# Moving the next quad's first score products in front of the transposed maxima and denominators, and one more maximum unit in front of the middle value products

## The chip, the cores and the metric

The kernel runs on the 8 cores of one Trainium2 chip. Each core computes 256 tokens of one of the two sequences, with no exchange between cores. The metric is the device time of the slowest core in microseconds; the median of 3 runs of the kernel before is 125.98 us (125.81 to 125.98).

## The reference

One transformer layer over x of shape 2 x 1024 x 128 in float32, in two halves:

```
x = x + layernorm(attention(layernorm(x)))
x = x + layernorm(feed_forward(layernorm(x)))
```

The attention has 16 heads of 64 columns. Keys and values are one and the same matrix of 64 columns, shared by all heads, with one null row in front of it; the mask is causal; `softmax(q k^T) k` per head is joined and multiplied with Wout. The feed-forward part is a mixture of 8 experts with 352 hidden units each, two experts per token by a softmax gate, and a shared expert with 192 units; every expert is `silu(x w1) * (x w3)` times w2.

## The kernel before, in words

**Tiling.** A core holds every fourth token of its sequence, 256 in all, and all 1024 keys. The 16 heads go in 4 quads of 4 heads. Within a quad the queries are 1024 columns: 8 groups of 32 tokens, each with 4 heads. Float32 accuracy comes from splitting operands into a high and a low part, so that most products are made as high times high and the rest; `q_split` holds the high queries and, under them, their low part, `q_hi` the high queries again and, in 8 rows, the rows of maxima.

**Maxima.** The softmax subtracts a row maximum, found a quad ahead of its use. `maximum_unit` (line 795) multiplies a group of queries with the keys they see, in 14 units per quad of 130 to 512 columns, into one of the three banks of `misc`. VectorE reads each unit (`maxima`, lines 1194 and 1198), then takes the whole maxima per group (`whole_maxima`, line 1205, into `m_all`). `turn_maxima` (line 803) transposes them on TensorE into a `misc` bank, and `spread_rows` (line 1219, two halves) writes them as rows into `q_hi`. The low score products (line 842) read those rows, so they subtract the maximum; they wait for `rows_ready`. The high score products (line 838) don't need them.

**Banks.** `uses` lists every use of `misc` in the order in which TensorE makes them: maximum units, query products (`queries`, line 780, with ScalarE's high part at line 580 and VectorE's low part at line 1183), transposed maxima and denominators. `take` makes a use wait until the one three places before it has been read: a unit for VectorE's reading, query products for VectorE's low part (`q_low`), transposed maxima for the rows, denominators for their transposition.

**Steps.** A quad is a list of steps: quads 1 and 2 have five each (key tiles 0; 1, 7; 2, 6; 3, 5; 4), quads 0 and 3 have six. In all 22 steps, 0 to 21; quad 1 opens with step 6, quad 2 with step 11, quad 3 with step 16. `score(s)` makes the scores of step s into `scores`; in the first step of a quad all high products come first, then all low ones. ScalarE takes the exponential (lines 663 and 670), GpSimd adds up the exponentials for the denominators (line 420), and `weigh(s)` (line 894, and 901 for the edge keys) multiplies the exponentials with the values. `denominators(q)` (line 809) turns the sums of quad q into a `misc` bank at the end of quad q + 1; VectorE takes their reciprocals (`normalize`, lines 1227 to 1243).

**Order.** The order of TensorE's work is written by hand. The main loop goes over the steps: at step s it makes the scores of s + 1, then what `FILL` lists for the place of s in its quad (maximum units, query products, denominators, transposed maxima, each for another quad), with `weigh` of the steps that `WEIGH_AT` names in between: in quads 1 and 2 that is step 0 at place 0, steps 1 and 2 (the middle ones) at place 2, steps 3 and 4 at place 4. VectorE reads in the order of `FILL` too, except that it takes a quad's denominators last. SyncE moves each quad's queries from `q_split` to `q_hi` by one DMA. After the last quad come the projection, two layer norms, the gate, and the feed-forward part, in which GpSimd scales the hidden units (line 546).

Of the kernel before, what the change touches and what calls it, by code (L numbers as in the profile page):

```python
# [61 lines left out]
def sandwich_layer(nc, x_own, x_keys, wq, wide_f, wide_b, wout, w_up, sw2, w2, select, out):  # L62
# [11 lines left out]
    QUADS = HEADS // QH  # L74
# [27 lines left out]
    steps, place, start = [], [], []  # L102
# [8 lines left out]
    S, NPB, QB = len(steps), 3, 3  # L111
# [3 lines left out]
    WEIGH_AT = [(0,), (), (1, 2), (), (3, 4)]  # L115
    BLOCK_STEPS = 2
# [13 lines left out]
    def edge_groups(s):  # L130

        q = steps[s][0]
        if s == start[q + 1] - 1:
            return (KB // 2, KB) if q == QUADS - 1 else (0, KB)
        return (0, KB // 2) if s == LQ + BLOCK_STEPS - 1 else None
# [16 lines left out]
    for g in range(KB):  # L152
        seen = P * (g + 1) + 2
        n = -(-seen // CH)
# [12 lines left out]

    WARM = (16, 3, 3, 8)
    WARM_LOADED, WARM_UNITS = (0, 4, 8), (4, 7, 8)
    FILL = {0: ["max"] * 4, 1: ["max"] * 4 + ["q"], 2: ["max"] * 5, 3: ["max", "den", "mt"], 4: []}  # L170

    def fill_of(q):
        if q == QUADS - 1:
            return {0: [("den", q - 1, 0)]}
        made, count = {}, 0
        for pos, kinds in (FILL if q else FIRST_FILL).items():
            made[pos] = []
# [33 lines left out]
    with ExitStack() as ctx:  # L211
# [133 lines left out]
        def step_cols(s):  # L345
            return scores[:, s % 2, :, :].rearrange("p b n -> p (b n)")
# [410 lines left out]
        def _(pe):  # L757
            def take(use):

                n = use_no[use]  # L760
                if n >= MB:
                    kind, q, i = uses[n - MB]
                    if kind == "q":
                        pe.wait_ge(q_low, 2 * (q + 1))
                    elif kind == "max":
                        pe.wait_ge(unit_max, U * q + i + 1)
                    elif kind == "mt":
                        pe.wait_ge(rows_ready, 2 * q + i + 1)
                    else:
                        pe.wait_ge(den_turned, q + 1)  # L770
                return misc[:, n % MB, :]
# [38 lines left out]
                                   start=True, stop=True, skip_group_check=True)  # L810
                mm.then_inc(den_filled, 1)

            def score(s):
                q, parts = steps[s]
                par, pos = q % 2, place[s]
                if pos == 0:

                    pe.wait_ge(q_low, 2 * (q + 1))
                if q == 0 and pos in (0, BLOCK_STEPS):
                    pe.wait_ge(q_copied, 1 if pos == 0 else 2)  # L820
                if s >= 2:

                    pe.wait_ge(probs_ready, s - 1)
                    if edge_groups(s - 2):
                        pe.wait_ge(edge_ready, edges_after[s - 2])

                at, made = 0, []
                for kb, t0, t1 in parts:

                    end, col, masked = at + QH * (t1 - t0), QH * t0, t0 == GQ * kb  # L830
                    while at < end:
                        n = min(end, (at // CH + 1) * CH) - at

                        made.append((kb, step_cols(s)[:, at:at + n], slice(col, col + n), masked, at % CH == 0))
                        at, col, masked = at + n, col + n, False

                def high(kb, dst, cols, masked, first):
                    pe.matmul(dst, k_hi[:, kb * P:(kb + 1) * P], q_split[:, q % QB, cols], start=first, stop=False,  # L838
                              skip_group_check=True)

                def low(kb, dst, cols, masked, first):
                    return pe.matmul(dst, k_lo[:, kb * P:(kb + 1) * P], q_hi[:, par, cols], start=False, stop=True,  # L842
                                     skip_group_check=True)

                second = any(t1 > P for _, _, t1 in parts)
                if pos == 0 or s in (BLOCK_STEPS, LQ + BLOCK_STEPS):

                    for part in made:
                        high(*part)
                    if q == 0:  # L850
                        pe.wait_ge(kv_low, 1 if pos == 0 else 2)
                    else:
                        pe.wait_ge(q_moved[q - 1], 16)
                    for part in made:

                        pe.wait_ge(rows_ready, 2 * q + (2 if part[2].stop > COLS // 2 else 1))
                        mm = low(*part)
                else:
                    if pos == 1:
                        pe.wait_ge(rows_ready, 2 * q + (2 if second else 1))  # L860
                    for part in made:
                        high(*part)
                        mm = low(*part)
                for _, dst, _, masked, _ in made:
                    if masked:
                        mm = pe.matmul(dst[:, 0:P], identb, maskt, start=False, stop=True, skip_group_check=True)  # L866
                if edge_groups(s):
                    e0, e1 = (QH * g for g in edge_groups(s))
                    dst, last = step_cols(s)[0:KB, at:at + e1 - e0], slice(GQ * e0 + GQ - 1, GQ * e1, GQ)
                    pe.matmul(dst, k_hi[:, P:N + 1:P], q_split[:, q % QB, last], start=True, stop=False)  # L870
                    pe.matmul(dst, k_lo[:, P:N + 1:P], q_hi[:, par, last], start=False, stop=True)
                    mm = pe.matmul(dst, identb[0:KB, 0:KB], maske[0:KB, e0:e1], start=False, stop=True,
                                   skip_group_check=True)
                mm.then_inc(scores_ready, 1)
# [5 lines left out]
            def weigh(s):  # L880
                q, parts = steps[s]
                pe.wait_ge(probs_ready, s + 1)
                if place[s] == 0 and q:

                    pe.wait_ge(o_copied, q)
                bank = o_ps[:]
                if s >= LQ + BLOCK_STEPS:
                    bank = take(("o", q, 1)) if s == LQ + BLOCK_STEPS else O_LAST
                off = 0
                for kb, t0, t1 in parts:  # L890
                    w, dst = QH * (t1 - t0), slice(QH // 2 * t0, QH // 2 * t1)
                    src = probs[:, step_no[s] % NPB, off:off + w] if kb else psums[:, q % 2, QH * t0:QH * t1]
                    for odd in range(2):
                        mm = pe.matmul(bank[odd * DH:(odd + 1) * DH, dst], v_sb[:, kb, :], parity_of(src, odd),  # L894
                                       start=kb == 0 and (t0 == 0 or q == QUADS - 1), stop=False, skip_group_check=True)
                    off += w if kb else 0
                if edge_groups(s):
                    pe.wait_ge(edge_ready, edges_after[s])
                    g0, g1 = edge_groups(s)
                    for odd in range(2):  # L900
                        mm = pe.matmul(bank[odd * DH:(odd + 1) * DH, P // 2 * g0 + GQ - 1:P // 2 * g1:GQ], v_edge[:],
                                       edge_of(q, g0, g1, odd), start=False, stop=False, skip_group_check=True)
                mm.then_inc(av_done, 1)
# [113 lines left out]
            def make(q, pos, part):  # L1017
                for kind, of, i in fill_of(q).get(pos, [])[part]:
                    if kind == "q":
                        queries(of)  # L1020
                    elif kind == "max":
                        maximum_unit(of, i)
                    elif kind == "mt":
                        turn_maxima(of)
                    else:
                        denominators(of)

            for s, (q, _) in enumerate(steps):
                pos, last = place[s], s == start[q + 1] - 1
                if last:  # L1030

                    make(q, pos, slice(None))
                if s + 1 < S and s + 1 >= BLOCK_STEPS:
                    score(s + 1)
                if not last:
                    make(q, pos, slice(0, 2))
                for n in WEIGH_AT[pos] if 0 < q < QUADS - 1 else (pos,):
                    if BLOCK_STEPS <= start[q] + n < S - 1:
                        weigh(start[q] + n)
                if not last:  # L1040
                    make(q, pos, slice(2, None))
                if s == LQ + BLOCK_STEPS:
                    denominators_of_block(0).then_inc(den_filled, 1)

                    take(("proj", QUADS - 1, 0))
                    pe.wait_ge(wout_centered, 1)
                    pe.wait_ge(o_done, QUADS - 1)
                    project(0, range(PAIRS - 2))
# [463 lines left out]
```

## Time and profile before

| | |
|---|---|
| median of 3 runs | 125.98 us |
| the profiled execution's own time | 125.95 us |
| its span on the slowest core (core 0) | 124.2 us |
| spans of the 8 cores | 122.7 to 124.2 us |
| mean granted TensorE clock of the cores | 0.988 to 1.000 of full speed |
| busy: TensorE matmul, VectorE, ScalarE, GpSimd | 93%, 73%, 62%, 64% of the span |

The span goes from the first to the last instruction of a core; the time of a run has a little more around it. In the timelines PE is TensorE's matmuls, PEld its weight loads, DVE VectorE, ACT ScalarE and POOL GpSimd. Matmuls overlap, and their ends are modelled, so their starts say more than their durations. L842 is line 842 of the kernel before.

### The profile page before, as it was taken

Reading aid. Unit: us, or ns where it says so; the run is one execution under the profiler, and the core shown is the slowest. Engines: PE = TensorE matmul, PEld = TensorE weight load, DVE = VectorE, ACT = ScalarE, POOL = GpSimd, SP = SyncE. Lnnn points to the kernel's source line nnn. Section 1 sums busy time; section 2 is a strip of 40 time slices with the busy share of each in tenths; the row PEclk is TensorE's granted clock in tenths of the full one; section 3 lists DMA queues with packets and bytes.
Section 4 is the critical chain, followed back from the end, with each engine's and each line's share of the span. In section 5 each row is a group of like instructions: output and inputs, shape, how many; then the busy total and the mean of one; then the engine's idle time right before and its main releaser. Section 6 shows DMA issues by size and latency. Waiting matters only on the chain.

```text
span 124.2 us, 2357 instructions; the slowest of 8 cores (122.7 to 124.2 us)
## 1 busy us (share of the span) xinstructions
PE 116.0 (93%) x795; PEld 83.2 (67%) x795; DVE 90.8 (73%) x251; ACT 77.4 (62%) x166; POOL 80.0 (64%) x82
## 2 busy tenths in 40 slices
PE   6998999999999999999999999999899999999960
PEld 2345667676846666276564566788499999988940
DVE  5586498887869668755757994685558498999923
ACT  4047895838498573059564633275857999965681
POOL 7012980698999999945899257087270899957700
PEclk9999999999999999999999999999999999999997
DMA  3899999147122250400000000000000000000001
GB/s 86 182 241 304 236 339 360 70 123 186 24 39 90 35 176 0 87 0 5 0 0 0 0 0 5 3 0 0 0 5 0 0 0 0 5 3 0 0 0 42
DMA packets 4463, 8.21 MB, mean 66 GB/s; under 512 B 412, under 2 KB 3676, under 8 KB 4324
## 3 DMA queue, kind: packets, MB, share of 16 engines
q1 hardware_dynamic: 4452, 8.07, 24.1%
q8 instruction: 6, 0.10, 0.4%
q14 instruction: 5, 0.04, 0.1%
HBM read 7.15 MB, written 0.13 MB: 59 GB/s over the span
## 4 chain that ended last, share of the span: by engine, by line
PE 70%; POOL 12%; issue 6%; DVE 5%; ACT 4%; POOLq 1%; DVEq 0%
PE o_ps L894 12%; POOL probs L546 12%; PE misc L795 10%; PE misc L951 8%; PE scores L842 8%; PE scores L838 7%; PE scores L1104 4%; PE misc L894 3%; PE misc L809 2%; PE misc L780 2%; PE scores L951 2%; DVE q_hi L1219 2%; PE misc L942 2%; PE scores L866 2%; PE misc L803 1%
## 5 line engine op out<-in xcount | busy, mean ns | idle before, releaser
L420 POOL TENSOR_TENSOR psums<-psums,probs 128x512 f32<-128x512 f32 (+6 forms) x27 | 30.0, 1110 | 9.2 <-issue 3.4
L670 ACT ACTIVATE probs<-scores 128x512 f32<-128x512 f32 (+3 forms) x20 | 15.3, 768 | 14.7 <-PE scores L866 7.3
L546 POOL TENSOR_TENSOR probs<-probs,comb_wide 128x256 f32<-128x256 f32 x22 | 18.5, 876 | 6.6 <-ACT comb_wide L741 4.5
L1194 DVE CUSTOM_DVE_ANT_0 misc<-misc,wideb_sb 128x258 f32<-128x258 f32 (+2 forms) x32 | 14.6, 471 | 8.0 <-PE misc L795 7.9
L481 POOL TENSOR_TENSOR wu_lo<-wu_raw,wu_hi 128x752 fp32r<-128x752 f32 x8 | 14.3, 1796 | 3.4 <-ACT wu_hi L585 3.4
L838 PE MATMUL scores<-q_split,keys_both 128*128 128x512 f32 (+3 forms) x48 | 15.9, 363 | 0.0
L1410 DVE TENSOR_TENSOR q_split<-probs,q_hi 128x256 fp32r<-128x256 f32 (+1 forms) x24 | 14.9, 644 | 1.2 <-ACT q_hi L729 1.2
L842 PE MATMUL scores<-q_hi,keys_both 128*128 128x512 f32 (+3 forms) x48 | 15.1, 353 | 0.7 <-DVE q_hi L1219 0.6
L1198 DVE TENSOR_REDUCE m_part<-misc 128x1 f32<-128x384 f32 (+2 forms) x24 | 12.9, 552 | 0.8 <-PE misc L795 0.7
L795 PE MATMUL misc<-keys_both,q_split 128*128 128x258 f32 (+5 forms) x42 | 11.6, 362 | 0.6 <-DVE m_part L1194 0.6
L894 PE MATMUL o_ps<-probs,v_sb 128*64 128x256 f32 (+6 forms) x108 | 12.0, 352 | 0.0
L729 ACT ACTIVATE q_hi<-probs 128x256 fp32r<-128x256 f32 (+1 forms) x24 | 9.6, 418 | 3.0 <-POOL probs L546 3.0
L842 PEld LDWEIGHTS scores<-q_hi,keys_both 128*128 128x128 f32 x48 | 8.9, 188 | 3.0 <-issue 1.6
L663 ACT ACTIVATE psums<-scores 128x512 f32<-128x512 f32 (+1 forms) x6 | 4.4, 742 | 10.3 <-PE scores L866 6.4
L951 PE MATMUL misc<-key_scale 128*128 128x512 bf16 x31 | 9.9, 491 | 1.0 <-POOL eps_sb L470 1.0
L1104 PE MATMUL scores<-xo_hi,wu_hi 128*128 128x256 f32 (+1 forms) x46 | 9.7, 291 | 0.8 <-DVE probs L1404 0.4
L1404 DVE TENSOR_TENSOR probs<-xk_sb,scores 128x256 f32<-128x256 f32 (+1 forms) x23 | 9.2, 411 | 1.4 <-ACT xk_sb L718 1.4
L838 PEld LDWEIGHTS scores<-q_split,keys_both 128*128 128x128 f32 x48 | 8.6, 188 | 2.0 <-issue 0.8
L894 PEld LDWEIGHTS o_ps<-probs,v_sb 128*64 128x64 f32 x108 | 6.5, 136 | 4.7 <-issue 2.9
L795 PEld LDWEIGHTS misc<-keys_both,q_split 128*128 128x128 f32 x42 | 6.6, 189 | 4.3 <-issue 2.4
L718 ACT ACTIVATE xk_sb<-scores 128x256 f32<-128x256 f32 (+1 forms) x23 | 8.6, 381 | 1.1 <-DVE probs L1404 0.8
L1104 PE MATMUL scores<-xo_hi,wu_lo 128*128 128x256 f32 (+1 forms) x46 | 9.1, 279 | 0.0
(195 smaller groups left out, 262.0 us busy)
## 6 DMA issues: line engine op xcount, KB each, us to landing
wu_raw<-w_up SPq DMA_DIRECT2D x8, 376.0 KB, 6.3
down_w<-w SPq DMA_DIRECT2D x1, 1408.0 KB, 13.2
q_hi<-q_split SPq DMA_DIRECT2D x3, 256.0 KB, 5.2
wout_sb<-wout SPq DMA_DIRECT2D x1, 512.0 KB, 8.9
heads_out<-select SPq DMA_DIRECT2D x1, 504.0 KB
psums<-wq SPq DMA_DIRECT2D x1, 384.0 KB, 6.6
xk_sb<-x_keys SPq DMA_DIRECT2D x2, 128.0 KB, 2.8
xk_sb<-x_keys SPq DMA_DIRECT2D x1, 256.0 KB, 4.9
```

What stands on the lines that cost most here:

```text
L420: eng.tensor_tensor(acc, acc, probs[:, step_no[s] % NPB, off:off + w], ALU.add).then_inc(summed, 1)
L481: pool.tensor_tensor(wu_lo[:, :, chunk(c)], wu_raw[:, c % NRAW, :, :], wu_hi[:, :, chunk(c)].bitcast(F32), ALU.subtract).then_inc(up_low, 1)
L546: pool.tensor_tensor(hidden[0:rows, i % NH, :], hidden[0:rows, i % NH, :], comb_wide[0:rows, gate, :], ALU.mult).then_inc(scaled, 1)
L670: done = act.activation(probs[:, step_no[s] % NPB, 0:total(parts) - first], step_cols(s)[:, first:total(parts)], ACT.Exp)
L795: mm = pe.matmul(bank[:, 0:n], queries_now[:, g * P:(g + 1) * P], k_hi[:, c0:c0 + n], start=True, stop=True)
L838: pe.matmul(dst, k_hi[:, kb * P:(kb + 1) * P], q_split[:, q % QB, cols], start=first, stop=False, skip_group_check=True)
L842: return pe.matmul(dst, k_lo[:, kb * P:(kb + 1) * P], q_hi[:, par, cols], start=False, stop=True, skip_group_check=True)
L894: mm = pe.matmul(bank[odd * DH:(odd + 1) * DH, dst], v_sb[:, kb, :], parity_of(src, odd), start=kb == 0 and (t0 == 0 or q == QUADS - 1), s ...
L951: pe.matmul(bank.rearrange("p (j n) -> p j n", j=CH // P), some, some.unsqueeze(1).broadcast_to([P, CH // P, P]), start=True, stop=True, s ...
L1104: mm = pe.matmul(up_bank(i)[0:rows, m, :], weights[:, m, c0:c0 + rows], tokens[:], start=m == 0 and weights is wu_hi and tokens is xo_hi, ...
L1194: dve.tensor_tensor_reduce(out=bank, in0=bank, in1=maskn[:, 3 * P + 2 - n:], scale=1.0, scalar=LOWEST, op0=ALU.add, op1=ALU.max, accum_out ...
L1410: dve.tensor_tensor(hidden_lo[0:rows, i % NHS, :], hidden[0:rows, i % NH, :], hidden_hi[0:rows, i % NHS, :].bitcast(F32), ALU.subtract).th ...
```

## The change

The lists of fill work change. In quads 1 and 2 place 0 gets a fifth maximum unit and place 1 one less. The transposed maxima and the denominators go from place 3 to place 4, the last of the quad, in the opposite order. `score` takes work to do between its high and its low products. At the end of quad 0 this is `weigh` of the quad's last step, while the transposed maxima stay ahead of the scores; at the ends of quads 1 and 2 it is the transposed maxima and the denominators. At place 2 of quads 1 and 2 three maximum units instead of two stand ahead of `weigh` of the middle steps. In quad 3 nothing changes.

```
-    FILL = {0: ["max"] * 4, 1: ["max"] * 4 + ["q"], 2: ["max"] * 5, 3: ["max", "den", "mt"], 4: []}
+    FILL = {0: ["max"] * 5, 1: ["max"] * 3 + ["q"], 2: ["max"] * 5, 3: ["max"], 4: ["mt", "den"]}
+    UNITS_AHEAD = 3
...
-            def score(s):
+            def score(s, meanwhile=None):
...
                     for part in made:
                         high(*part)
+                    if meanwhile:
+                        meanwhile()
                     if q == 0:
                         pe.wait_ge(kv_low, 1 if pos == 0 else 2)
...
-                if last:
+                ahead = UNITS_AHEAD if 0 < q < QUADS - 1 and pos == 2 else 2
 
+                def weigh_steps():
+                    for n in WEIGH_AT[pos] if 0 < q < QUADS - 1 else (pos,):
+                        if BLOCK_STEPS <= start[q] + n < S - 1:
+                            weigh(start[q] + n)
+
+                if last and q == 0:
                     make(q, pos, slice(None))
-                if s + 1 < S and s + 1 >= BLOCK_STEPS:
-                    score(s + 1)
-                if not last:
-                    make(q, pos, slice(0, 2))
-                for n in WEIGH_AT[pos] if 0 < q < QUADS - 1 else (pos,):
-                    if BLOCK_STEPS <= start[q] + n < S - 1:
-                        weigh(start[q] + n)
-                if not last:
-                    make(q, pos, slice(2, None))
+                    score(s + 1, weigh_steps)
+                elif last and q < QUADS - 1:
+                    score(s + 1, lambda: make(q, pos, slice(None)))
+                    weigh_steps()
+                elif not last:
+                    if s + 1 >= BLOCK_STEPS:
+                        score(s + 1)
+                    make(q, pos, slice(0, ahead))
+                    weigh_steps()
+                    make(q, pos, slice(ahead, None))
```

## Rows read from the trace of the kernel before

**Rows 1.** The page, chain of waits that ended last: shares of the span by engine.

```profile
PE 70%; POOL 12%; issue 6%; DVE 5%; ACT 4%; POOLq 1%; DVEq 0%
```

**Rows 2.** What TensorE waited for, 30 to 72 us: total us, times, longest.

```profile
PE scores L842 <- DVE q_hi L1219: 0.6, 3, 0.2
PE misc L795 <- DVE m_part L1194: 0.6, 2, 0.3
```

**Rows 3.** Timeline of TensorE, end of quad 0: start us, us, engine, line, operation.

```profile
35.14 0.74 PE L838 MATMUL scores<-q_split,keys_both 128*128 128x512 f32 x2
36.08 1.01 PE L842 MATMUL scores<-q_hi,keys_both 128*128 128x512 f32 x2 [0.20 <-DVE q_hi L1219]
...
37.09 0.66 PE L894 MATMUL o_ps<-probs,v_sb 128*64 128x192 f32 x8
...
37.90 0.50 PE L838 MATMUL scores<-q_split,keys_both 128*128 128x512 f32 x1
```

**Rows 4.** Timeline of TensorE, quad 1: step 8 to the start of step 10.

```profile
40.91 0.39 PE L838 MATMUL scores<-q_split,keys_both 128*128 128x512 f32 x1
...
41.94 0.66 PE L795 MATMUL misc<-keys_both,q_split 128*128 128x258 f32 x3
42.89 0.44 PE L795 MATMUL misc<-keys_both,q_split 128*128 128x384 f32 x1 [0.29 <-DVE m_part L1194]
43.30 0.98 PE L780 MATMUL misc<-early 128*128 128x256 f32 x6
...
45.85 1.95 PE L894 MATMUL o_ps<-probs,v_sb 128*64 128x448 f32 x16
47.73 0.80 PE L795 MATMUL misc<-keys_both,q_split 128*128 128x386 f32 x3
48.37 0.39 PE L838 MATMUL scores<-q_split,keys_both 128*128 128x512 f32 x1
```

**Rows 5.** Timeline of VectorE, quad 1: units 1, 4 and 5, low queries.

```profile
40.33 0.14 DVE L1194 DVE_READ_ACCUMULATOR2_ANT m_part<- 128x1 f32 x1
...
42.34 0.43 DVE L1194 CUSTOM_DVE_ANT_0 misc<-misc,wideb_sb 128x258 f32<-128x258 f32 x1 [0.45 <-PE misc L795]
...
42.70 0.55 DVE L1198 TENSOR_REDUCE m_part<-misc 128x1 f32<-128x384 f32 x1
...
44.95 1.41 DVE L1183 TENSOR_TENSOR q_split<-misc,q_split 64x512 fp32r<-64x512 f32 x2 [0.89 <-ACT q_split L580]
```

**Rows 6.** Groups of instructions by form, TensorE, 30 to 72 us: units of 384 columns.

```profile
L795 PE MATMUL misc<-keys_both,q_split 128*128 128x384 f32 x10 | 3.1, 359 | 0.6 <-DVE m_part L1194 0.6
```

**Rows 7.** Timeline of TensorE, end of quad 1.

```profile
49.15 0.38 PE L795 MATMUL misc<-keys_both,q_split 128*128 128x258 f32 x1
49.47 1.08 PE L809 MATMUL misc<-psums,key_scale 128*64 128x512 f32 x4
50.48 0.39 PE L803 MATMUL misc<-wide_sb,m_all 128*8 128x128 f32 x2
...
51.73 1.01 PE L842 MATMUL scores<-q_hi,keys_both 128*128 128x512 f32 x2 [0.21 <-DVE q_hi L1219]
```

**Rows 8.** The chain that ended last, in order of time: second low product of step 11.

```profile
52.25 0.50 PE scores L842
```

**Rows 9.** Timeline of VectorE, end of quad 1: unit 13, whole maxima, spread rows.

```profile
49.63 0.42 DVE L1194 CUSTOM_DVE_ANT_0 misc<-misc,wideb_sb 128x258 f32<-128x258 f32 x1
...
50.15 0.18 DVE L1205 TENSOR_REDUCE m_all<-m_part 128x8 f32<-128x24 f32 x1
50.90 1.29 DVE L1219 TENSOR_TENSOR q_hi<-misc,wide_sb 8x512 fp32r<-8x512 f32 x2 [0.57 <-PE misc L803]
```

**Rows 10.** Timeline of TensorE, end of quad 2: transposed maxima.

```profile
66.03 0.39 PE L803 MATMUL misc<-wide_sb,m_all 128*8 128x128 f32 x2
```

**Rows 11.** Timeline of TensorE, quad 2: units 4 to 6, start of step 14.

```profile
58.47 0.66 PE L795 MATMUL misc<-keys_both,q_split 128*128 128x258 f32 x3
...
59.70 0.39 PE L838 MATMUL scores<-q_split,keys_both 128*128 128x512 f32 x1
```

## The prediction, made before the changed kernel was seen

> **What bounds the kernel now.** I read the chain that ended last first: TensorE holds 70% of it [rows 1]. So from the first scores on, what TensorE waits for is time of the kernel, and work of other engines counts only where it makes TensorE wait. TensorE's waits come next. In the attention two kinds recur: the low products of a quad's first scores wait three times for the spread rows (L1219), and a maximum unit waits twice for VectorE's reading of an earlier unit (L1194) [rows 2]. Each is printed as 0.2 to 0.3 us, less than it costs, because modelled ends of matmuls run into the gap; start times are the better measure. The timelines below therefore give starts. The profiled execution took 125.95 us around a span of 124.2 us; the median of the runs is 125.98 us. The 1.75 us outside the span are taken as unchanged, so a microsecond saved on the path is one off the median. I number the maximum units of a quad 0 to 13 and the steps 0 to 21: step 6, 11 and 16 open quads 1, 2 and 3. A unit may start when the use of `misc` three places before it has been read.
>
> **Edit 1, end of quad 0.** The products of step 5 with the values go between the high and the low products of step 6. From the first high product to the first value product 1.95 us pass [rows 3]. The 2,048 columns and masks of step 8 take 1.03 us, from 40.91 to 41.94 [rows 4], so about 0.9 us is waiting and change of form; I take 0.75 as waiting. The value products take 0.81 us (37.09 to 37.90) and do not need the rows, so they cover the wait: TensorE is 0.75 us earlier from 37.9 on. What is late next is VectorE. Its work from the spread rows to unit 1 of quad 1 does not move, and unit 1 is read at 40.33 plus 0.14 [rows 5]. That end sets what follows.
>
> **Edit 2, the fifth unit of place 0 (unit 4).** In quad 1 it now stands in front of step 8 and must find unit 1 read: 40.47, and 0.04 for the release, gives 40.51. With 0.23 for a unit of 258 columns that has waited (my estimate: its columns at the pace of 0.17 per 384, and 0.1 for the restart) and 1.03 for step 8, unit 5 starts at 41.78. VectorE begins a read 0.40 us after the unit's start (41.94 to 42.34 [rows 4, 5]), 0.46 for the 126 columns more, so at 42.24; it takes 0.55 [rows 5], and the query products of quad 3, which need that bank, start at 42.84. Before it was 43.30 [rows 4]. The wait of unit 7 (42.89 [rows 4]) goes, because unit 4 has been read by then. Gain so far 0.46 us; the rest of the 0.75 was eaten by unit 4's own wait.
>
> **Edit 3, three units instead of two ahead of the middle values' products.** In quad 1 the third is unit 10, and the use three before it is the query products of quad 3. Before, unit 10 stood behind sixteen value products, at 47.73; VectorE's low part of those queries ended at 44.95 + 1.41 = 46.36 [rows 5], hidden. It ends 3.06 us after the products' start, so now at 45.90, and unit 10 starts at 45.95, where its turn comes some 0.7 us earlier. Behind the waiting unit stand all sixteen products, and nothing of TensorE's can pass. With 0.35 for it (my estimate: 0.17 for its columns, 0.1 for the restart and 0.1 for the change of form behind it) they start at 46.30 instead of 45.85 and take 1.88; two units follow with 0.45 (0.64 for three [rows 4]); step 10 starts at 48.63 instead of 48.37. So **quad 1 loses 0.26 us** up to there, and all of edits 1 and 2 is gone in it. Bounds: if the low part were in time, step 10 would be 0.46 early; if it ended at 46.36 as before, unit 10 would start at 46.41 and step 10 at 49.09, 0.72 late. I take 0.26, from the chain of rows, between the two.
>
> A unit that has waited lasts 0.44 us in the trace (at 42.89 [rows 4]) against a mean of 0.359 for its form [rows 6]: its weight load wasn't hidden. The Trainium skill, "TensorE: Matmul & The Clock Gate", section "Step-by-step: what each phase is for", says that the queue pulls weight loads ahead of matmuls that are running. By that rule the two new waits would cost 0.08 us less each and the sum would be 0.16 us lower; the row speaks against it where the wait sits in front of the load, and I go by the row.
>
> **Edit 4, ends of quads 1 and 2: high products, transposed maxima, denominators, low products.** Before: unit 13 at 49.15, denominators 49.47, maxima 50.48, first low 51.73 [rows 7], second low 52.25 [rows 8]. The denominators' 1.01 us covered the reading of unit 13; the high products covered part of the spreading. Both covers change places: now the high products cover the reading, the denominators the spreading. The chain underneath stays: unit 13 is read from 0.40 us after its start, 0.52 us (49.63 to 50.15), whole maxima 0.18 [rows 9], release 0.05, so the maxima can't be transposed before 1.15 us after unit 13. Before it was 1.33. Unit 13 takes 0.3 us before work of another kind (49.15 to 49.47 [rows 7]) and two high products some 0.45, so they are through 0.75 us after its start, and **a new wait of some 0.4 us stands in front of the transposed maxima**. From there the first low product comes after 1.25 us and the second after 1.77 (50.48 to 51.73 and 52.25), as VectorE's two spreads last 1.29 [rows 9]; maxima and denominators fill TensorE for 0.20 + 1.01 us of that, and a change of form fills the rest. So each end gains 1.33 - 1.15 = 0.18 us and not its 0.7 us of waiting. Bounds: nothing, if unit 13's read starts no earlier than the 0.48 it does now and the changes of form cost 0.1; 0.3, if they cost nothing. With 0.26 lost, quad 2 opens 0.08 late. At the end of quad 2 the transposed maxima stood at 66.03 behind the same denominators [rows 10]; I take the same 0.18 there. The order of banks (maxima before denominators) is VectorE's own order already, so no read moves. No DMA is issued at another place; SP's and POOL's queues pass nothing.
>
> **Edit 2 in quad 2.** There are no query products there. Units 4 to 7 and the wait between take 58.47 to 59.70, 1.23 us [rows 11]; their 1,284 columns in a stream take about 0.65 (1,154 columns 0.64, 0.1 of it a change of form [rows 4]). The saving is **0.58 us**. Its cost elsewhere is nothing: unit 10 here needs unit 7, read by about 60.4, while its turn comes at about 60.7, 0.3 us of slack. Bounds: 0, if unit 7 still waits; 0.6.
>
> **Sum:** + 0.08 - 0.58 - 0.18 = - 0.68 us, so 125.98 - 0.68 = **125.3 us**. The last quad's VectorE work starts with the spread rows and follows them, and the feed-forward part starts with TensorE's last products, so nothing there should take it back.
>
> **Rivals.** (a) *Unit 10 finds its bank free*: for it, 0.75 us are won ahead of it; against it, the low part of the queries follows the products by 3.06 us whatever TensorE does. Gains 0.46 + 0.18 + 0.58 + 0.18 = 1.4, time 124.6. (b) *The early unit 4 saves nothing in quad 2*, because unit 7 then waits for something the trace hides; for it, the wait printed is 0.3 and not 0.58. Then 0.08 - 0.18 = - 0.10, time 125.9, no measurable change. (c) *Slower*: the place is unit 10 of quad 1, the price the sixteen products behind it. If the early unit 4 frees no bank earlier in either quad, the query products start at 43.30 as before, unit 10 starts at 46.41 and step 10 is 0.72 us late, against 0.18 at each of two ends: + 0.36, time 126.3. It decides from query products not before 43.2 together with a quad 2 that gains nothing. Against it: the wait of unit 7 hangs on one reading (42.34) that can start earlier.
>
> **How the numbers follow.** The forecast as worked out has 0.58; (a) 0.18; (b) 0.13; (c) 0.11. What a measurement can tell from no change is about 0.2%, 0.25 us. The forecast and (a) are faster: 0.76; (b) is within: 0.13; (c) is slower: 0.11. The forecast's own bounds (end of quad 0.2 either way, unit 10 by 0.3) reach 124.9 to 125.7. The range goes to 124.7 towards (a) and to 125.85 towards (b), and leaves (c) out.
>
> **What would show it.** Right: the low products of step 6 follow value products without a gap; unit 7 of quads 1 and 2 doesn't wait; unit 10 in quad 1 waits about 0.7 us for VectorE's low queries (L1183); the transposed maxima wait for the whole maxima (L1205) about 0.4 us at the ends of quads 1 and 2, and the low products there hardly. Wrong: no wait at unit 10, a low product that still waits over 0.4 us in quads 2 and 3, or a gain that is there at 67 us and gone at 97.

## The result, and the profile after

The changed kernel takes 125.44 us (median of 8 runs) against 125.97 us of the kernel before: ratio 0.9959, 95% interval 0.9944 to 0.9974, some 0.52 us faster where 0.68 was forecast. The profiled execution took 125.27 us around a span of 123.5 us; its slowest core is core 7, in the kernel before it was core 0. Cores start a few tenths apart, so starts are compared below from one fixed point: the first product of the transposed maxima at the end of quad 0, which no edit moves against what is ahead of it (34.83 us in the kernel before, 34.65 in the changed one).

What TensorE waited for in the attention of the changed kernel (total us, times, longest):

```profile
PE misc L804 <- DVE m_all L1215: 0.7, 2, 0.3
PE misc L796 <- DVE q_split L1193: 0.5, 1, 0.5
PE misc L781 <- DVE m_part L1208: 0.4, 1, 0.4
PE o_ps L897 <- ACT o_sb L603: 0.2, 1, 0.2
```

Both kinds of [rows 2] are gone. Four others stand in their place: the transposed maxima wait for the whole maxima, unit 10 waits for the low queries, the query products wait for unit 5's bank, and the first value products of quad 1 wait for ScalarE's copy of the heads. Line 804 answers to 803 of before, 796 to 795, 781 to 780, 839 and 843 to 838 and 842, 897 to 894, 810 to 809.

Timeline of TensorE in the changed kernel, end of quad 0 and quad 1 up to step 10 (start, us, instruction):

```profile
34.96 0.73 PE L839 MATMUL scores<-q_split,keys_both 128*128 128x512 f32 x2
35.62 0.66 PE L897 MATMUL o_ps<-probs,v_sb 128*64 128x192 f32 x8
...
36.43 0.73 PE L843 MATMUL scores<-q_hi,keys_both 128*128 128x512 f32 x2
...
38.93 1.08 PE L897 MATMUL o_ps<-psums,v_sb 128*64 128x512 f32 x4 [0.24 <-ACT o_sb L603]
39.94 0.79 PE L796 MATMUL misc<-keys_both,q_split 128*128 128x386 f32 x3
...
41.60 0.71 PE L796 MATMUL misc<-keys_both,q_split 128*128 128x384 f32 x3
42.68 0.98 PE L781 MATMUL misc<-early 128*128 128x256 f32 x6 [0.36 <-DVE m_part L1208]
...
44.62 0.66 PE L796 MATMUL misc<-keys_both,q_split 128*128 128x386 f32 x2
45.78 0.44 PE L796 MATMUL misc<-keys_both,q_split 128*128 128x386 f32 x1 [0.50 <-DVE q_split L1193]
46.16 1.95 PE L897 MATMUL o_ps<-probs,v_sb 128*64 128x448 f32 x16
...
48.04 0.61 PE L796 MATMUL misc<-keys_both,q_split 128*128 128x384 f32 x2
48.49 0.39 PE L839 MATMUL scores<-q_split,keys_both 128*128 128x512 f32 x1
```

The low products (36.43) follow value products without a wait, where [rows 3] has one of 0.20 printed in front of them. The query products start 8.03 us after the fixed point instead of 8.47 [rows 4]. Then unit 10 stands at 45.78, 0.50 us printed as waiting, with the sixteen value products behind it at 46.16. Step 10 starts 13.84 us after the fixed point; before it was 13.54: TensorE came 0.44 us early to the query products and leaves the quad's middle 0.30 us late.

Timeline of TensorE in the changed kernel, end of quad 1, a part of quad 2, and its end:

```profile
49.27 0.38 PE L796 MATMUL misc<-keys_both,q_split 128*128 128x258 f32 x1
49.50 0.63 PE L839 MATMUL scores<-q_split,keys_both 128*128 128x512 f32 x2
50.45 0.39 PE L804 MATMUL misc<-wide_sb,m_all 128*8 128x128 f32 x2 [0.33 <-DVE m_all L1215]
50.77 1.08 PE L810 MATMUL misc<-psums,key_scale 128*64 128x512 f32 x4
51.78 0.94 PE L843 MATMUL scores<-q_hi,keys_both 128*128 128x512 f32 x2
...
52.72 1.52 PE L897 MATMUL o_ps<-probs,v_sb 128*64 128x320 f32 x12
...
58.55 0.72 PE L796 MATMUL misc<-keys_both,q_split 128*128 128x384 f32 x3
59.11 0.39 PE L839 MATMUL scores<-q_split,keys_both 128*128 128x512 f32 x1
...
64.12 0.38 PE L796 MATMUL misc<-keys_both,q_split 128*128 128x258 f32 x1
...
65.30 0.39 PE L804 MATMUL misc<-wide_sb,m_all 128*8 128x128 f32 x2 [0.33 <-DVE m_all L1215]
65.62 1.08 PE L810 MATMUL misc<-psums,key_scale 128*64 128x512 f32 x4
66.62 0.73 PE L843 MATMUL scores<-q_hi,keys_both 128*128 128x512 f32 x3
```

And VectorE there:

```profile
49.70 0.43 DVE L1204 CUSTOM_DVE_ANT_0 misc<-misc,wideb_sb 128x258 f32<-128x258 f32 x1 [0.16 <-PE misc L796]
...
50.22 0.18 DVE L1215 TENSOR_REDUCE m_all<-m_part 128x8 f32<-128x24 f32 x1
50.88 1.29 DVE L1229 TENSOR_TENSOR q_hi<-misc,wide_sb 8x512 fp32r<-8x512 f32 x2 [0.48 <-PE misc L804]
```

From unit 13 to the transposed maxima 1.18 us pass (49.27 to 50.45) instead of 1.33 [rows 7], although the denominators no longer stand between: VectorE's reading and whole maxima set the time, and TensorE waits. From there the first low product takes 1.33 us instead of 1.25: no wait is printed in front of it, so it is late because it now stands behind the denominators and not because of the rows. In quad 2, units 5 to 7 take 0.56 us and no wait stands among them, where [rows 11] has four units and a wait in 1.23.

### The profile page after: what moved, and what is told of

It reads as the page before. It is cut to its first block, busy times and chain, and to the rows that moved or that the text cites. A ratio compares the mean times of both kernels' runs of the same rounds, so it can differ in the third digit from the quotient of the medians.

```text
span 123.5 us, 2357 instructions; the slowest of 8 cores (122.4 to 123.5 us)
## 1 busy us (share of the span) xinstructions
PE 115.1 (93%) x795; PEld 82.9 (67%) x795; DVE 91.7 (74%) x251; ACT 77.4 (63%) x166; POOL 79.7 (65%) x82
## 4 chain that ended last, share of the span: by engine, by line
PE 69%; POOL 12%; issue 7%; ACT 5%; DVE 4%; POOLq 1%; DVEq 0%
PE o_ps L897 12%; POOL probs L547 12%; PE misc L796 10%; PE misc L954 8%; PE scores L843 7%; PE scores L839 6%; PE scores L1114 4%; PE misc L897 3%; PE misc L810 2%; PE misc L781 2%; PE scores L954 2%; PE misc L945 2%; PE scores L869 1%; PE misc L804 1%; DVE q_split L1193 1%
```

## The experiments

Twelve kernels were run, each beside the kernel before. This table has their ratios with 95% intervals, and from their traces, as medians over the eight cores, the start of four things after the fixed point: the query products in quad 1, the last value product for the edge keys at the end of quads 1 and 2, the first projection product; and the end of the span.

```
run                        ratio   95% interval      queries  end q1  end q2  project    end
before                                                 8.48   19.45   34.80    41.95   89.38
changed kernel             0.9959  0.9944 0.9974       8.03   19.62   34.36    41.51   88.90
e2 end of quad 0 alone     0.9956  0.9939 0.9973       8.10   19.06   34.41    41.55   88.98
e4 unit 4 alone            0.9930  0.9906 0.9955       8.31   19.29   34.07    41.22   88.67
e3 ends of quads alone     0.9980  0.9964 0.9996       8.48   19.34   34.70    41.85   89.26
e5 third unit alone        1.0054  1.0037 1.0071       8.47   20.20   35.55    42.70   90.18
e1 third unit in quad 2    0.9904  0.9891 0.9918       8.03   18.91   33.66    40.81   88.19
e6 e1 without quad ends    0.9925  0.9911 0.9938       8.02   19.00   33.79    40.94   88.35
e13 e1, two units ahead    0.9924  0.9897 0.9951       8.02   18.90   33.71    40.85   88.28
e8 e1, unit 13 at place 2  0.9903  0.9888 0.9918       8.02   19.09   33.58    40.73   88.16
e10 e1, values ahead       0.9909  0.9895 0.9923       8.03   18.61   33.11    40.87   88.29
e14 e10, GpSimd early      0.9905  0.9877 0.9934       8.02   18.61   33.11    41.01   88.44
e12 e10, constants late    0.9890  0.9860 0.9920       8.02   18.61   33.11    40.25   87.70
e11 e10 in q1, e8 in q2    0.9857  0.9829 0.9885       8.02   18.61   33.10    40.25   87.65
```

Each column comes from one profiled execution per kernel. The columns tell apart what the times can't: where two kernels have the same order of work up to a point, their columns agree to about 0.01 us there (8.02 or 8.03 for the query products of nine kernels, 18.61 at the end of quad 1 for four). The intervals of the ratios are some 0.15 to 0.3% to either side, and the plain medians of the same runs give ratios up to 0.0017 higher.

### One part alone: four kernels

**e2**, the value products between high and low products at the end of quad 0 and nothing else (against the changed kernel):

```
-    FILL = {0: ["max"] * 5, 1: ["max"] * 3 + ["q"], 2: ["max"] * 5, 3: ["max"], 4: ["mt", "den"]}
-    UNITS_AHEAD = 3
+    FILL = {0: ["max"] * 4, 1: ["max"] * 4 + ["q"], 2: ["max"] * 5, 3: ["max", "den", "mt"], 4: []}
+    UNITS_AHEAD = 2
```

> Only the end of quad 0 is as in the changed kernel; the lists of fill work are those of before, two units ahead. My theory: the 0.75 us of waiting in front of the low products go, the middle of it is eaten by ScalarE's copy of the heads, on which the first value products of quad 1 now wait, and 0.5 us stay, because no unit 4 stands in the way and unit 10 stays behind the value products: 125.5 us, ratio 0.996. Rival: VectorE's fixed work up to unit 1 of quad 1 takes all of it back whatever the order of the units, 126.0 us, ratio 1.000.

0.9956, the forecast 0.996; the rival's 1.000 is out. 0.39 us are left at the end of quad 1, less than the 0.5 expected, and nothing is lost after. The trace shows where most of the 0.75 us of the prediction goes:

```profile
39.32 1.08 PE L897 MATMUL o_ps<-psums,v_sb 128*64 128x512 f32 x4 [0.24 <-ACT o_sb L603]
```

The value products wait for ScalarE's copy of quad 0's heads, as in the changed kernel (38.93); in the kernel before no such wait is among TensorE's [rows 2].

**e4**, unit 4 at place 0 and nothing else (against the kernel before):

```
-    FILL = {0: ["max"] * 4, 1: ["max"] * 4 + ["q"], ...
+    FILL = {0: ["max"] * 5, 1: ["max"] * 3 + ["q"], ...
```

> Only the fifth unit at place 0 (quads 1 and 2), everything else as before. My theory: in quad 1 it brings 0.16 us (the query products start at 43.14 instead of 43.30, bound by the reading of unit 5), in quad 2 0.56 us, together 0.72: 125.25 us, ratio 0.9943. Rival: the wait of unit 7 printed as 0.29 us is all there is, or comes back at unit 8: 0 to 0.3 us, 125.7 to 126.0 us.

0.9930. The query products come 0.17 us earlier (0.16 expected), quad 2 is 0.57 shorter (0.56): the small wait printed in [rows 2] was the rival's ground, and it does not hold.

**e3**, the ends of quads 1 and 2 alone (against the changed kernel):

```
-    FILL = {0: ["max"] * 5, 1: ["max"] * 3 + ["q"], ...
-    UNITS_AHEAD = 3
+    FILL = {0: ["max"] * 4, 1: ["max"] * 4 + ["q"], ...
+    UNITS_AHEAD = 2
...
                 if last and q == 0:
                     make(q, pos, slice(None))
-                    score(s + 1, weigh_steps)
+                    score(s + 1)
+                    weigh_steps()
```

> Only the ends of quads 1 and 2 are as in the changed kernel (high products, transposed maxima, denominators, low products). My theory: the chain from unit 13 over its reading, the whole maxima, their transposition and the spread rows is as long as before, so the wait moves in front of the transposed maxima (0.3 us and more each) and 0.15 us at quad 1 and 0.05 at quad 2 are won: 125.8 us, ratio 0.998. Rival: the low products' waits of some 0.7 and 0.4 us are gone: 124.9 us, ratio 0.991.

0.9980, as forecast: 0.11 us at quad 1 (0.15 expected), none at quad 2 (0.05 expected; 34.70 - 19.34 against 34.80 - 19.45). TensorE's waits in it:

```profile
PE misc L804 <- DVE m_all L1216: 0.8, 2, 0.4
PE misc L796 <- DVE m_part L1205: 0.6, 2, 0.3
PE scores L843 <- DVE q_hi L1230: 0.2, 1, 0.2
```

Of the three waits of the low products in [rows 2] one is left, that of quad 0; the other two turned into two in front of the transposed maxima, 0.4 us each as printed where 0.2 were. The wait moved along one chain.

**e5**, the third unit alone (against the changed kernel):

```
-    FILL = {0: ["max"] * 5, 1: ["max"] * 3 + ["q"], 2: ["max"] * 5, 3: ["max"], 4: ["mt", "den"]}
+    FILL = {0: ["max"] * 4, 1: ["max"] * 4 + ["q"], 2: ["max"] * 5, 3: ["max", "den", "mt"], 4: []}
...
                 if last and q == 0:
                     make(q, pos, slice(None))
-                    score(s + 1, weigh_steps)
+                    score(s + 1)
+                    weigh_steps()
```

> Only the third unit ahead of the middle value products in quads 1 and 2, everything else as before. My theory: in quad 1 unit 10 waits until VectorE's low part of the queries ends (46.36 in the kernel before) and the sixteen products behind it start 0.7 to 0.9 us late; step 10 is 0.72 us late, nothing is won in quad 2: 126.7 us, ratio 1.0055. Rival: the unit finds its bank or the value products would have waited anyway: 126.0 us, ratio 1.000.

1.0054: slower, by 0.75 us at the end of quad 1 (0.72 expected), and quad 2 unchanged (15.35 both). Timelines of TensorE and VectorE in it:

```profile
45.37 0.66 PE L796 MATMUL misc<-keys_both,q_split 128*128 128x386 f32 x2
46.52 0.44 PE L796 MATMUL misc<-keys_both,q_split 128*128 128x386 f32 x1 [0.49 <-DVE q_split L1194]
46.89 1.95 PE L897 MATMUL o_ps<-probs,v_sb 128*64 128x448 f32 x16
```

```profile
45.06 1.41 DVE L1194 TENSOR_TENSOR q_split<-misc,q_split 64x512 fp32r<-64x512 f32 x2 [0.88 <-ACT q_split L581]
```

The low queries end at 46.47 and unit 10 starts at 46.52. So one part of the change costs more than the forecast's whole gain. The four parts alone add up to -0.39 - 0.73 - 0.10 + 0.75 = -0.47 us at the end of quad 2, and the changed kernel has -0.44. Part of this closeness is luck: up to the end of quad 1 the parts add up to 0.09 us of loss and the changed kernel has 0.17, in quad 2 to 0.56 of gain and it has 0.61.

### Undoing the part that costs

**e1**, the third unit in quad 2 only:

```
-                ahead = UNITS_AHEAD if 0 < q < QUADS - 1 and pos == 2 else 2
+                ahead = UNITS_AHEAD if q == QUADS - 2 and pos == 2 else 2
```

> The changed kernel with three units ahead in quad 2 alone; quad 1 keeps two, so that unit 10 stays behind the value products. My theory: the wait of unit 10 on VectorE's low queries goes, step 10 starts 0.46 us before its place in the kernel before instead of 0.3 behind it, and the rest is as in the changed kernel: 0.46 + 0.15 + 0.56 + 0.05 = 1.2 us under the kernel before, 124.85 us, ratio 0.9905. Rival: what was won ahead of unit 10 is lost at another wait of quad 1 (unit 8 or the value products): as the changed kernel, ratio 0.996.

0.9904, 124.80 us. The end of quad 1 comes 0.71 us earlier than in the changed kernel and nothing takes it back.

**e6**, e1 with the transposed maxima and denominators at place 3 again:

```
-    FILL = {0: ["max"] * 5, ..., 3: ["max"], 4: ["mt", "den"]}
+    FILL = {0: ["max"] * 5, ..., 3: ["max", "den", "mt"], 4: []}
```

> The same as e1_third_only_quad2, but the transposed maxima and the denominators are back at place 3, in front of the next scores. My theory: the ends of quads 1 and 2 are worth 0.2 us in all: 125.05 us, ratio 0.992. Rival: with TensorE earlier the reading of unit 13 limits more than before and the new order is worth 0.5 us and more: ratio 0.9945; or nothing: 0.9905.

0.9925; by the columns the new order at both ends is worth 0.09 + 0.04 = 0.13 us, less than the 0.2 expected.

**e13**, e1 with two units ahead in quad 2 as well:

```
-    UNITS_AHEAD = 3
+    UNITS_AHEAD = 2
```

> e1_third_only_quad2 with two units ahead in quad 2 too, so that the third unit is nowhere. My theory: in quad 2 the third unit costs nothing and only lets VectorE read unit 13 a little sooner, worth 0.08 us: 124.9 us, ratio 0.991. Rival: the third unit is what fills VectorE's idle time behind unit 9 and is worth 0.3 us: ratio 0.9928.

0.9924; the two intervals overlap, so the ratio can't tell the theories apart. The columns can: quad 2 is 0.06 us longer than in e1 (33.71 - 18.90 against 33.66 - 18.91), near the 0.08 expected and far from 0.3.

### What the new wait is worth

**e8**, unit 13 at place 2, ahead of the last step's scores:

```
-    FILL = {..., 2: ["max"] * 5, 3: ["max"], 4: ["mt", "den"]}
+    FILL = {..., 2: ["max"] * 6, 3: [], 4: ["mt", "den"]}
```

> e1_third_only_quad2 with unit 13 at place 2, ahead of the last step's scores and so some 0.8 us earlier on TensorE. My theory: at the ends of the quads the chain over VectorE's reading limits, and VectorE reads units 11 to 13 one behind the other; in quad 1 unit 13 is read no earlier (bound by unit 10), in quad 2 0.25 us earlier: 0.25 us under e1_third_only_quad2, ratio 0.9885. Rival: the wait in front of the transposed maxima goes altogether, 0.35 us at each end: ratio 0.985; or nothing comes of it: 0.9905.

0.9903: nothing over e1. The columns show why: quad 2 is 0.26 us shorter, as expected, but quad 1 is 0.18 longer. In quad 1 unit 13 now waits itself, since its bank is that of unit 10, which was just read (timeline of TensorE):

```profile
48.20 0.39 PE L796 MATMUL misc<-keys_both,q_split 128*128 128x258 f32 x1 [0.37 <-DVE m_part L1204]
```

The expectation followed VectorE's reading and left out the bank of the unit that was moved.

**e10**, e1 with value products of a step ahead of the transposed maxima:

```
                 elif last and q < QUADS - 1:
-                    score(s + 1, lambda: make(q, pos, slice(None)))
-                    weigh_steps()
+                    score(s + 1, lambda: (weigh(s - 1), make(q, pos, slice(None))))
+                    weigh(s)
```

> e1_third_only_quad2, and at the ends of quads 1 and 2 the value products of the step before the last (some 0.9 us, which wait for nothing) stand between the high products and the transposed maxima. My theory: the wait in front of the transposed maxima is waiting and nothing else, so it goes, 0.35 us at each end: 0.7 us under e1_third_only_quad2, ratio 0.985. Rival: the low products come 0.9 us of TensorE's work later, ScalarE's exponentials and copy of the heads follow, and the first value products of the next quad wait for them: the gain is given back, ratio 0.9905 or more.

0.9909. The waits at the transposed maxima are gone and 0.30 and 0.25 us are won at the two quads' ends (end of quad 2: 33.11 against 33.66), yet the projection starts 0.06 us later than in e1. So the rival's outcome came, but not by its way: no value product waits for ScalarE anew. The projection waits for VectorE's heads of quad 2. Timelines of e10, TensorE, VectorE, GpSimd:

```profile
75.76 1.58 PE L945 MATMUL misc<-wout_sb,heads_out 128*128 128x128 f32 x12 [0.55 <-DVE heads_out L1253]
```

```profile
70.89 1.07 DVE L1372 TENSOR_SCALAR take_mean<-wide_sb 128x128 f32<-128x128 f32 x1
...
73.78 1.83 DVE L1253 TENSOR_TENSOR heads_out<-o_sb,inv 128x512 f32<-128x512 f32 x1
```

```profile
70.86 1.54 POOL L421 TENSOR_TENSOR psums<-psums,probs 128x384 f32<-128x384 f32 x2 [2.61 <-issue]
...
73.28 1.79 POOL L482 TENSOR_TENSOR wu_lo<-wu_raw,wu_hi 128x752 fp32r<-128x752 f32 x1
```

In e1 the same two VectorE instructions take 0.23 and 0.85 us:

```profile
70.49 0.23 DVE L1372 TENSOR_SCALAR take_mean<-wide_sb 128x128 f32<-128x128 f32 x1
...
72.53 0.85 DVE L1253 TENSOR_TENSOR heads_out<-o_sb,inv 128x512 f32<-128x512 f32 x1
```

VectorE's chain from the spread rows to the heads lasts 10.0 us in e10 (65.58 to 75.61) and 8.25 in e1 (65.13 to 73.38); the two stretched instructions are 0.84 + 0.98 of the 1.8. `heads_out` started while GpSimd's low part ran and ended 0.54 us after it (75.07 to 75.61), about its own working time. In e10 the transposed maxima at the end of quad 2 start 0.32 us later than in e1 (30.27 against 29.95 us after the fixed point, medians of the eight cores), and with them VectorE's chain, while TensorE's value products and so GpSimd's sums come some 0.55 us earlier: GpSimd's instructions now fall onto VectorE's.

### Is it GpSimd, or is VectorE's chain just too long?

Two theories: `heads_out` is late because GpSimd's instructions hold up VectorE's (the port theory), or because VectorE's chain is too long by itself (the length theory).

**e14**, e10 with GpSimd's last low part of the expert weights ahead of its sums for quad 3:

```
-            for c in range(LOW_FIRST + len(LOW_ON_POOL), NCHUNK - 1):
+            for c in range(LOW_FIRST + len(LOW_ON_POOL), NCHUNK):
                 low_experts(c)

             for s in range(LQ, LQ + BLOCK_STEPS):
                 add_up(pool, s)
-            low_experts(NCHUNK - 1)
```

> e10_weigh_ahead, with GpSimd's last low part of the expert weights in front of its sums for quad 3, where it was idle, instead of behind them; VectorE's order is untouched. Port theory: heads_out meets no GpSimd instruction any more and takes 0.7 to 0.8 us instead of 1.83, the projection's wait of 0.5 us goes: 124.35 us, ratio 0.9865, though take_mean still takes 1.1 us. Length theory: VectorE's chain from the spread rows to the heads is too long by itself and nothing changes: ratio 0.9909.

0.9905, no better than e10, and the projection comes 0.14 us later still. Taken by the time alone this speaks for the length theory; the instructions say otherwise. Timelines of VectorE and GpSimd in e14:

```profile
68.40 1.86 DVE L1252 TENSOR_TENSOR heads_out<-o_sb,inv 128x512 f32<-128x512 f32 x1
...
71.32 1.22 DVE L1265 SCALAR_TENSOR_TENSOR x_rest<-x_sum,x_sb 128x256 f32<-128x256 f32 x1
...
74.77 0.69 DVE L1252 TENSOR_TENSOR heads_out<-o_sb,inv 128x512 f32<-128x512 f32 x1
```

```profile
66.18 3.53 POOL L482 TENSOR_TENSOR wu_lo<-wu_raw,wu_hi 128x752 fp32r<-128x752 f32 x2
...
70.57 1.68 POOL L421 TENSOR_TENSOR psums<-psums,probs 128x384 f32<-128x384 f32 x1 [0.86 <-issue]
```

The `heads_out` of quad 2 takes 0.69 us, as the port theory said. But the GpSimd instruction that was moved now stands under the `heads_out` of quad 1, 5 us earlier on the same chain of VectorE, and stretches that one to 1.86: GpSimd ends at 69.71, `heads_out` 0.55 us later. Being late, the chain then meets GpSimd's next sum (70.57 to 72.25) with `x_rest`, which takes 1.22 us instead of 0.41. The collision moved; the expectation had followed one VectorE instruction and not the chain.

The length of the chain decides between the two theories. From the spread rows to the heads of quad 2 it lasts 8.25 us in e1, 10.03 in e10 and 10.17 in e14 (medians of the eight cores), and VectorE is idle for the same 0.31 us of it in all three. Without what `heads_out`, `x_rest` and `take_mean` take beyond 0.69, 0.41 and 0.23 us, it is 8.05 us in each. So the whole difference is in instructions that met one of GpSimd; the chain is not too long by itself.

**e12**, e10 with two of VectorE's instructions behind the heads of quad 2:

```
-            link(without_mean(x_rest[:], x_sb[:], x_sum[:], TB))
-            link(dve.tensor_scalar(take_mean[:], ident, -1.0 / D, None, ALU.add))
             normalize_quad(QUADS - 2)
+            link(without_mean(x_rest[:], x_sb[:], x_sum[:], TB))
+            link(dve.tensor_scalar(take_mean[:], ident, -1.0 / D, None, ALU.add))
```

> e10_weigh_ahead, with VectorE's x_rest and take_mean behind the normalization of quad 2's heads instead of in front of it. Both theories of e10_weigh_ahead's lost 0.5 us agree that VectorE's way to the heads of quad 2 is too long there. Port theory: take_mean (1.07 us instead of 0.23) and heads_out (1.83 instead of 0.8) stood behind GpSimd instructions; here take_mean is out of the way and heads_out comes some 1.5 us earlier, while GpSimd is between two instructions or in a short one: the projection does not wait, 124.35 us, ratio 0.9865. Length theory: only the 0.7 us of the two instructions count, the wait of 0.5 us goes too: the same 0.9865. If heads_out meets GpSimd's low part of the expert weights again, ratio 0.990.

`heads_out` takes 0.76 us there, and `take_mean`, now under GpSimd's low part, 1.69, where nobody waits for it:

```profile
72.62 0.76 DVE L1253 TENSOR_TENSOR heads_out<-o_sb,inv 128x512 f32<-128x512 f32 x1
...
74.29 1.69 DVE L1373 TENSOR_SCALAR take_mean<-wide_sb 128x128 f32<-128x128 f32 x1
```

```profile
73.94 1.96 POOL L482 TENSOR_TENSOR wu_lo<-wu_raw,wu_hi 128x752 fp32r<-128x752 f32 x1
```

The projection starts 0.62 us earlier than in e10 and the end comes 0.59 us earlier. The ratio, 0.989, has an interval of 0.986 to 0.992 that holds both the 0.9865 and the 0.990 of the expectation; the columns decide for the first. As both theories gave that first figure, this run shows that the remedy works and does not choose between them.

**e11**, each remedy in the quad where it won:

```
+    FILL_2 = {**FILL, 2: FILL[2] + ["max"], 3: []}
...
-                    score(s + 1, lambda: make(q, pos, slice(None)))
-                    weigh_steps()
+                    score(s + 1, lambda: (q == 1 and weigh(s - 1), make(q, pos, slice(None))))
+                    weigh(s) if q == 1 else weigh_steps()
```

(FILL_2 is the list of quad 2.)

> e1_third_only_quad2, with the value products ahead of the transposed maxima in quad 1 alone (as in e10_weigh_ahead) and unit 13 at place 2 in quad 2 alone (as in e8_unit13_place2). My theory: each of the two runs had a quad that gained and one that lost, 0.30 us at the end of quad 1 and 0.25 at the end of quad 2; together they are kept, since nothing in quad 3 comes later than the spread rows: 0.55 us under e1_third_only_quad2, 124.25 us, ratio 0.986. Rival: VectorE's chain in quad 3 or the projection takes whatever comes earlier than in e1_third_only_quad2: ratio 0.990.

0.9857, interval 0.9829 to 0.9885, 124.4 us: the fastest kernel of the study by its ratio, 1.8 us under the kernel before by that, 1.6 by the medians and 1.7 by the end of the span, and about 1.3 under the changed one. Its columns equal those of e12 to 0.05 us and the two intervals overlap, so it is not shown to be faster than e12. `take_mean` takes 0.23 us in it and `heads_out` of quad 2 0.69; that of quad 1 still meets GpSimd and takes 0.99.

## Why the prediction was right, and where it was not

**Bounds now** held: TensorE's waits were the kernel's time, and microseconds won at the end of quad 2 (0.44) are won at the end of the span (0.48). Nothing after quad 2 took anything back in the changed kernel.

**Edit 1.** The low products' wait went, as said. The forecast had TensorE 0.75 us early until unit 4 has to wait. That step failed: it overlooked that the first value products of quad 1 also wait for ScalarE's copy of the heads (0.24 us printed at 38.93). They start 4.28 us after the fixed point, only 0.39 earlier than in the kernel before (39.50 there), and units 2 to 4 then pass in 0.63 us with hardly a wait. e2 shows the edit's worth with no early unit 4: 0.39 us.

**Edit 2 in quad 1** came out at 0.45 us up to the query products against a forecast of 0.46. Its last link was right: the query products wait for the reading of unit 5 (0.36 us printed at 42.68). Its first was not what the run shows: unit 4 stands where the forecast put it, but TensorE, held up by ScalarE, reaches it just as unit 1 has been read.

```profile
40.14 0.14 DVE L1204 DVE_READ_ACCUMULATOR2_ANT m_part<- 128x1 f32 x1
```

That reading ends at 40.28, 5.63 us after the fixed point (forecast 5.64), so the limit that was named would have held unit 4 at the same place. That two limits fall together there is luck. By the runs, edit 1 alone brings 0.38 us of the 0.45 (8.10 in e2) and unit 4 alone 0.17 (8.31 in e4); they overlap.

**Edit 3** was right in mechanism and size: unit 10 stands at 11.13 us after the fixed point (forecast 45.95 - 34.83 = 11.12), step 10 is 0.30 us late (0.26). e5 measured its price by itself, 0.75 us, and e1 what its removal gives, 0.71. The wait is printed as 0.50 us.

The unit that waited lasts 0.44 us again, and its weight load (PEld) starts together with it, once the low queries are there. A second row shows that the prediction read too much into the 0.44: unit 2 of quad 1 lasts as long behind value products, with no wait at all. Timelines of the weight loads and of TensorE, one instruction each:

```profile
45.78 0.19 PEld L796 LDWEIGHTS misc<-keys_both,q_split 128*128 128x128 f32 x1 [0.88 <-DVE q_split L1193]
```

```profile
39.94 0.44 PE L796 MATMUL misc<-keys_both,q_split 128*128 128x386 f32 x1
```

So the 0.1 us beyond a unit in a stream is no price of waiting alone. The rule of the Trainium skill that the prediction quotes ("TensorE: Matmul & The Clock Gate", section "Step-by-step: what each phase is for") is neither borne out nor refuted by it: here the load itself waited for the bank.

**Edit 4** was right in its mechanism: the new wait of 0.3 us stands in front of the transposed maxima, and the chain over VectorE stayed. Its size was off: 0.18 us at each end were forecast; e3 measured 0.11 and 0, e6 against e1 0.09 and 0.04. The mis-sized term is "maxima and denominators fill TensorE for 0.20 + 1.01 us of that, and a change of form fills the rest": they and the change of form take 1.33 us (50.45 to 51.78), more than the 1.25 of the spread rows, and release plus reading took 1.18 instead of 1.15. At the end of quad 2, where the low products wait only for the first half of the rows, that is all of the gain. The lower bound given, nothing, was met there.

**Edit 2 in quad 2**: 0.58 forecast, 0.57 measured in e4.

**Sum.** -0.68 forecast, -0.44 at the end of quad 2 and -0.52 by the ratio measured. The ends of the quads explain 0.36 - 0.13 = 0.23 of the 0.24 between the first two.

**Rivals.** (a), unit 10 with its bank free, is e1, at 1.2 us and not 1.4, for the same term. (b) is refuted by e4. (c) named the right place and price, and e5 is the kernel where it happens; it did not decide here, because the queries' products did come 0.45 us earlier and quad 2 kept its gain.

Not tried: why the low products behind the denominators start 0.08 us later than the streams' paces give, and whether another bank of `misc` would free unit 10 in quad 1.

## What to carry to other kernels

When a wait is covered by moving work in front of it, look at what the moved work itself waits for: here each unit needs the bank of the use three places before, and the same line of code was free in one quad and cost 0.75 us in the next. A wait on a chain through another engine (product, reading, product, reading) moves with the order and goes only when work that waits for nothing fills it, or when the chain starts earlier. And a summary of waits is no measure of them: 0.29 us printed was 0.57 us won.

## What the runs showed of the hardware

Some VectorE instructions stood still until a GpSimd instruction that ran already had ended. `heads_out`, a VectorE product of 128 x 512 from two SBUF tiles, took 0.69 us at its shortest and 1.83 and 1.86 us in e10 and e14. This holds through all fourteen kernels and eight cores: in each of the 183 cases in which a GpSimd instruction was running and had over 0.14 us to go, `heads_out` ended 0.54 to 0.56 us after it; in all others it took 0.69 us. The other way round, in the 96 cases in which a GpSimd sum of 128 x 256 began inside a `heads_out`, it ended 0.59 to 0.61 us after it, and it took 0.97 to 1.08 us instead of the 0.73 of the one that met none in e14. A 128 x 128 `tensor_scalar` took 0.23 us and, beside a GpSimd instruction, 1.07 and 1.69, ending 0.09 us after it. The Trainium skill, "SBUF — State Buffer", section "SBUF: two separate sides", says that the two engines share a pair of ports as an exclusive lock: a VectorE instruction in a mode that uses two ports, or one with two SBUF inputs against a GpSimd one that reads SBUF, excludes GpSimd's, and whoever starts first holds the pair for the whole instruction. With that rule the traces of e10, e12 and e14 agree (1.83, 1.69 and 1.86 us). What decides is when each starts, so 0.5 us won on TensorE can be lost on VectorE.
